# A four-layer graph network on one core: the second layer's gathers issued with nothing between them

### What is the reference?

```python
def weighted_midpoint_spmm(x_hyp, c, rows, cols, vals):
    gamma = 2.0 / jnp.clip(1.0 - c * jnp.sum(x_hyp * x_hyp, axis=-1, keepdims=True), EPS)
    gx = gamma * x_hyp
    num = jax.ops.segment_sum(vals[:, None] * gx[cols], rows, num_segments=N_NODES)
    den = jax.ops.segment_sum(vals * (gamma[:, 0] - 1.0)[cols], rows, num_segments=N_NODES)[:, None]
    ...
    return mobius_scalar_mul(0.5, two_mean, c)
...
h = jnp.maximum(_layernorm(x, axis=-1), 0.0)
x = x + _L1_gnn_ref(h, src, dst, edge_weight)
```

### Which lines change?

The clear and the wait behind each gather go, with their tile and semaphore. The gathers themselves, the ring, its wait and all other engines' programs stay as they are.

```diff
@@ -1339,7 +1339,6 @@
     slot, when_i = c.sb("slot", [P, SLOT_ROWS], I32), c.sb("when_i", [P, SLOT_ROWS], I32)
     when, chunk_row = c.sb("when", [P, SLOT_ROWS]), c.sb("chunk_row", [1, SLOT_ROWS], I32)
     got = c.sb("got", [P, KEPT, D + 1])
-    pause, paused = c.sb("pause", [P, 4]), c.sem("paused")
     count = [c.ps(f"count{k}", (P, 2 * BANK)) for k in range(BANKS)]
@@ -1374,8 +1373,6 @@
                     pool.wait_ge(added, (part - PARTS_KEPT + 1) * PART)
                 pool.indirect_dma_start(got[:, t % KEPT, :], None, rec_dram,
                                         bass.IndirectOffsetOnAxis(ap=slot[:, t:t + 1], axis=0)).then_inc(gathered[part % PARTS_KEPT], 16)
-                pool.memset(pause[:, :], 0.0).then_inc(paused, 1)
-                pool.wait_ge(paused, t + 1)
 
         @block.vector
         def _(dve):
```

### What does the profiler show before the change?

The page is one execution under the profiler, slowest core; times in us unless marked ns, Lnnn a source line. Parts: engine busy times, 40 slices in busy tenths (PEclk is TensorE's granted clock), DMA queues, the critical chain, the costliest instruction groups (busy, mean ns, idle before and its releaser), DMA issues. The chain is left out here.

```text
span 4339.1 us, 44248 instructions
## 1 busy us (share of the span) xinstructions
PE 1521.3 (35%) x10631; PEld 941.6 (22%) x10631; DVE 2915.4 (67%) x5610; ACT 1413.3 (33%) x3645; POOL 2054.1 (47%) x2740
## 2 busy tenths in 40 slices
PE   3270210110000000002654341422221388999989
PEld 2150110000000000001222110211111387444444
DVE  5875599984587889987886556478778767232131
ACT  1452311011466668441111112244444554010011
POOL 0047778736777740004887772577777330000000
PEclk6585555555555555555986655655555789999999
DMA  3000000005777740001233322688888175977845
GB/s 140 16 21 1 3 1 1 1 25 162 199 194 193 196 120 0 0 0 33 73 83 84 85 75 43 184 256 261 261 262 243 52 207 165 332 239 266 278 149 196
DMA packets 215404, 553.62 MB, mean 128 GB/s; under 512 B 46177, under 2 KB 112411, under 8 KB 214404
## 3 DMA queue, kind: packets, MB, share of 16 engines
q0 software_dynamic: 99984, 272.83, 23.1%
q1 hardware_dynamic: 115188, 278.18, 19.0%
HBM read 485.70 MB, written 65.20 MB: 127 GB/s over the span
## 5 line engine op out<-in xcount | busy, mean ns | idle before, releaser
L2901 PE MATMUL fourth_bank<-fourth_tile,fourth_z 128*128 128x512 f16 (+1 forms) x2800 | 559.9, 362 | 19.8 <-DVEq L3062 10.1
L2260 POOL DMA_INDIRECT heads_got<-rec,heads_slot x416 | 482.4, 1160 | 134.7 <-issue 89.6
L1781 POOL DMA_INDIRECT sum_got<-rec,sum_slot x416 | 439.3, 1056 | 132.6 <-issue 69.2
L1103 POOL DMA_INDIRECT table<-edges_record,edges_place x391 | 420.1, 1074 | 123.6 <-POOL table_pause L264 107.4
L1375 POOL DMA_INDIRECT blend_got<-rec,blend_slot x416 | 411.4, 989 | 128.5 <-POOL blend_pause L1377 117.0
L1477 PE MATMUL blend_count<-blend_mov,blend_stat 128*128 x1100 | 303.1, 425 | 290.2 <-DVE blend_stat L1432 272.6
L218 PE MATMUL edges_p_key<-kept_ident,edges_key_row 128*128 128x128 f32 x4 | 1.1, 425 | 983.3 <-DVEq L176 983.3
L2901 PEld LDWEIGHTS fourth_bank<-fourth_tile,fourth_z 128*128 128x128 f16 x2800 | 261.8, 99 | 311.8 <-issue 15.3
L1867 DVE TENSOR_TENSOR first_y<-first_y,sum_got 128x516 f32 x416 | 291.6, 701 | 33.3 <-DVE sum_got L1845 12.8
L2374 DVE TENSOR_TENSOR third_a_y<-third_a_y,heads_got 128x520 f32 x416 | 289.7, 696 | 1.2 <-DVE third_a_y L2374 0.2
L1431 DVE TENSOR_SCALAR blend_mov<-built_iota_low,built_low 128x800 f16 x550 | 243.7, 443 | 58.0 <-issue 48.5
(11 more groups left out here) (679 smaller groups left out, 4534.8 us busy)
## 6 DMA issues: line engine op xcount, KB each, us to landing
fourth_tile<-cs SPq DMA_DIRECT2D x100, 800.0 KB, 4.4
fourth_tile<-ct SPq DMA_DIRECT2D x100, 800.0 KB, 4.3
ct<-blend_cst SPq DMA_DIRECT2D x20, 1000.0 KB
heads_counts<-ct SPq DMA_DIRECT2D x25, 800.0 KB
cs<-heads_flipped SPq DMA_DIRECT2D x25, 800.0 KB, 5.4
attend_cnt<-ct SPq DMA_DIRECT2D x50, 256.0 KB, 3.0
sort_low_wide<-low SPq DMA_DIRECT2D x4, 3136.0 KB, 21.6
attend_cnt<-ct SPq DMA_DIRECT2D x25, 288.0 KB, 3.9
```

The costliest lines, as they stand in the source:

```text
L1103: pool.indirect_dma_start(table, bass.IndirectOffsetOnAxis(ap=K["place"][0:lanes, t:t + 1], axis=0), K["record"][0:lanes, t, :], None).the ...
L1781: pool.indirect_dma_start(got[:, t % (HELD * PART), :], None, rec_dram, bass.IndirectOffsetOnAxis(ap=slot[:, t:t + 1], axis=0)).then_inc(g ...
L2260: pool.indirect_dma_start(got[:, buf, r, :], None, rec_dram, bass.IndirectOffsetOnAxis(ap=slot[:, t:t + 1], axis=0)).then_inc(gathered[buf ...
L2901: last = pe.matmul(bank[m][:, 0:w], z2[s % 2][:, k, part, :], tile[:, n % RING, at:at + w], start=(k == 0 and part == 0), stop=(k == NB - ...
```

### How fast was the old version?

| | |
|---|---|
| median of 3 runs | 4332.36 us (4328.89 to 4342.54) |
| the profiled execution's own time | 4341.29 us |
| its span | 4339.1 us |
| GpSimd busy, share of the span | 2054.1 us, 47% |
| VectorE busy, share of the span | 2915.4 us, 67% |
| the 416 gathers of the second layer (L1375) | first start 2036.1 us, last 2638.5 us |

### Faster or slower?

The kernel now needs 1.7% less time.

| | before | after |
|---|---|---|
| median | 4337.17 us (8 runs) | 4263.85 us (8 runs, 4256.64 to 4267.64) |
| ratio | | 0.983, 95% interval 0.9819 to 0.9841 |
| first to last start of the 416 gathers | 2036.1 to 2638.5: 602.4 us | 2037.5 to 2565.2: 527.7 us |
| GpSimd busy, whole kernel | 2054.1 us | 1967.6 us |
| VectorE busy, whole kernel | 2915.4 us | 2922.2 us |

The change saves 73 us. The stretch from the first to the last start of the gathers is 74.7 us shorter, which is all of it.

What follows compares the result with a forecast made beforehand. The prediction took GpSimd's gathers to bound the second layer's loop: 416 x 0.10 = 42 us less, cut to 37 for the final groups and VectorE's early stretch, so 4332 - 37 = 4295 us, range 4262 to 4338.

Steps and rivals of the forecast that it cites:

- the ring: Second layer's loop: the ring of buffers does not hold the gathers back; only 2.2 us went to rows not yet added.
- the gathers set the loop's end: Second layer's loop, 2036 to 2655 us: GpSimd's 416 gathers, starting 1.45 us apart, set when it ends.
- VectorE's limit: Second layer's loop: VectorE becomes the limit only if the gathers gain more than about 118 us.
- The way to the other side: Second layer: back-to-back gathers stretch and slow VectorE's f16 compares; period 1.50 us, 21 us lost, 4353 us; slower: chance 0.12.
- the idle time before a gather: GpSimd, second layer: 0.27 us of wait today; the third layer's unspaced gathers still show 0.30 us of idle time.
- The saving of a quiet period: Second layer, undisturbed: period falls from 1.34 to 1.25 us, saving about 0.09 us, not 0.39.
- the stretch of a gather beside a busy VectorE: Second layer after the change: 0.10 us over the quiet period, making 1.35 us and 42 us less.
- VectorE's early stretch: Start of the second layer's loop, where VectorE alone sets the pace; part of the deduction from 42 to 37 us.
- the final groups: Final groups of the second layer's loop; part of the deduction from 42 to 37 us.
- The best case: Second layer: the quiet period all along, 416 x 0.20 = 83 us saved.
- the likeliest one: Whole kernel: 37 us less, 4295 us; faster by over 0.3% with chance 0.68.

### Why the forecast had the sign right and the gain at half its size

The forecast was 4295 us, a gain of 37 us over the 4332 us known then (the median of 3 runs). Measured were 4263.85 us against 4337.17 (8 runs each), a gain of 73 us.

The main cause, shown: before, every gather waited for the clear behind the gather ahead of it, so the clear's time lay in full between two gathers, and the gathers set the loop's end. With the clears kept and only the wait for them removed, the kernel took 4262.46 us, against 4263.85 with both removed and 4337 to 4339 before. The clears themselves cost GpSimd as much as ever there (416, 176 ns on average); they ran beside the 0.30 us that pass between two gathers anyway. A wait on a semaphore long since reached, with no clear, also took nothing (4257.28 us). So what cost 75 us was waiting for an instruction just issued: 72.6 us of clears put in series.

That the gathers set the loop's end was right. The forecast read this from their back-to-back starts, from 2.2 us of waiting for the ring, and from VectorE waiting for gathered rows; the gathers' stretch shrank by 74.7 us and the time by 73.3, one for one. It put VectorE's limit at a gain of about 118 us. That limit was not reached: after the change VectorE still waited 30.3 us for gathered rows, all of it behind 2400 us. The way to the other side that the forecast feared, gathers that slow VectorE down, did not come: its work in the loop took 429 us after and 422 before.

That the idle time before a gather would stay, at 0.30 instead of 0.27 us, was right: 122.5 us after, 117.0 before. The saving of a quiet period was about 0.09 us, as forecast. The forecast gave no reason for it, and the first theory made of it after the result, that the wait bought and cost nothing while the clear cost its own time, was wrong: the clear costs nothing unless it is waited for.

The term that was mis-sized is the stretch of a gather beside a busy VectorE. The forecast put 0.10 us of it on each gather of the new kernel, for a period of 1.35 us and 42 us of gain, then took off 5 more. Measured: gathers of 967 ns, only 0.02 over the undisturbed 0.945, and a period of 1.27 us, so (1.45 - 1.27) x 416 = 75 us. There are two reasons for it.

First, about half of the stretch in the old kernel, 0.11 us a period, sat on the clear and not on the gather, and so went away with it: 174 ns on average against 116 undisturbed, 0.058 x 416 = 24 us of the 75. The clear was held up by VectorE's fast f16 compares. With the compares in a slower form (scalar_tensor_tensor with a second SBUF input, 1.05 us instead of 0.44) every clear lasted 115 to 126 ns, although VectorE was busier. The Trainium skill, page SBUF — State Buffer, section "Who interferes with whom", names `tensor_scalar` among the VectorE operations that can hold GpSimd off; the trace agrees for the clear (0.23 to 0.37 us where it met a compare). The same page, in its box on DMAs issued from GpSimd, says that such operations also keep GpSimd from writing descriptors; its section "A bandwidth-pool intuition that's wrong (but worth ruling out)" gives a DMA of about 620 ns that took about 3100 beside a `tensor_copy`. Nothing of that size shows here, and the measurement decides: in all the kernels with these compares, the longest gather beside them lasted 1.15 us.

Second, the 0.10 us came from the wrong place. The gathers of the first and the third layer averaged 1056 and 1160 ns, and the forecast took a value from their neighbourhood, naming only their wider rows as a difference. The width is not the cause. With the third layer's VectorE products and additions cut to 65 columns and its rows as wide as before, its gathers fell from 1155 to 949 ns, at a DMA share of 0.93 instead of 0.83. What stretches a gather there is this work of VectorE, long instructions on two SBUF tensors (0.56 and 0.70 us each); whether their length or their two inputs count was not separated. The trace of the kernel before shows the same, laid over VectorE's timeline: in the third layer the gathers with none of the 520-column additions beside them averaged 0.95 us and the others 1.24; in the first layer, where no run was made, the figures around the 516-column additions are 0.95 and 1.10 us. In the second layer only the additions of 129 columns, 0.35 us each, have two such inputs. The nearest rows for the forecast were the old kernel's own gathers in this very loop, beside the same VectorE work: 989 ns on average, with 0.30 us between them a period of 1.29 us and a gain of 416 x 0.16 = 67 us.

The 5 us taken off for VectorE's early stretch and the final groups were not needed. The range, 4262 to 4338, held the result by 2 us, which owes something to luck. The best case, 83 us from an undisturbed period all along, was closer to the truth than the likeliest one.

### What carries over to other kernels?

Between two instructions of one engine, look at what starts behind what: a small instruction may be free in the gap that its neighbour leaves anyway (here 0.30 us), and costs its full, stretched length once the engine waits for it. Price the removal by the new start-to-start period, not by adding up the spans and the waits that disappear. Take a contention term from a stretch with the same partners (which operation, how many SBUF inputs, how long), not from the same instruction in another stage. Where the kernel before already shows the instruction beside those partners, its mean there is the first value to take.

### What did the hardware show that was not expected?

- An indirect gather on GpSimd lasted 101.29 us beside back-to-back `scalar_tensor_tensor` instructions with two SBUF inputs (1.03 and 0.34 us each, with no gap between them), and others 7.75 and 5.30 us; undisturbed it takes 0.95. Beside fast f16 compares with one input, at 79% VectorE busy time, it takes 0.967 us on average. A one-input instruction as long as the slow compare was not tried, so the length and the missing gaps are not separated from the second input. The Trainium skill, page SBUF — State Buffer, section "Who interferes with whom", says that a VectorE instruction with two SBUF inputs contends with a GpSimd instruction that reads SBUF and not with one that only writes it. The runs agree with both: the clears beside it stayed at 116 ns, and the gather, which takes its indices from SBUF, was held. The page infers that descriptor generation is spared; the gathers measured here, as timed by the profile, were not, though the runs do not show which part of a gather was held.
- From the end of one gather to the start of the next, 0.30 to 0.31 us pass, whether nothing stands between them, a wait whose signal came long before, or a clear of 0.12 to 0.39 us that nobody waits for.
